# Cross attention on eight cores: one weight split moved inside round 0, and the look-ahead rows of rounds 0 and 6 spread over other steps

## The diff under test

In round 0 VectorE makes the low part of the weight behind the rows of step 5 (`TURN_AT`) in place of behind those of step 2, and steps 6 and 7 have three and two rows in place of two and three. In round 6 the first five steps have 1, 2, 2, 3, 2 rows in place of two each. The rows in all and the arithmetic stay.

```diff
-ROWS_AT = [(2, 3, 2, 2, 1, 2, 2, 3)] + [(1, 3, 2, 2, 1, 2, 2, 3)] * 4 + [(1, 3, 2, 2, 1, 2, 2, 2), (2, 2, 2, 2, 2, 0, 0, 0), (0,) * 8]
+ROWS_AT = [(2, 3, 2, 2, 1, 2, 3, 2)] + [(1, 3, 2, 2, 1, 2, 2, 3)] * 4 + [(1, 3, 2, 2, 1, 2, 2, 2), (1, 2, 2, 3, 2, 0, 0, 0), (0,) * 8]
...
                         if s == Q_OUT_AT and x + 2 < NX:
                             q_out(x + 2)
-                        if s == WQ_LO_AT and x + Q_FIRST < NX:
+                        if s == (WQ_LO_AT if x > 0 else TURN_AT) and x + Q_FIRST < NX:
                             split_wq(x + Q_FIRST)
```

## The computation

```python
q, k, v = x @ Wq + bq, ctx @ Wk + bk, ctx @ Wv + bv      # 32 query heads of 32, 8 key/value heads of 32
scores = einsum('bkgld,bksd->bkgls', q, k) / sqrt(32) + mask
out = einsum('bkgls,bksd->bkgld', softmax(scores), v)
y = out.reshape(b, l, 1024) @ Wo + bo + x
return (y - mean(y)) * rsqrt(var(y) + 1e-6) * gamma + beta
```

## The kernel as it stood

| | |
|---|---|
| time, median of 3 | 377.82 us (377.47 to 377.87) |
| profiled execution | 377.42 us, span 374.5 us on the slowest core (373.1 to 374.5) |
| PE (matmul) busy | 355.5 us, 95% |
| DVE (VectorE) busy | 298.1 us, 80% |
| POOL (GpSimd) busy | 234.5 us, 63% |
| ACT (ScalarE) busy | 204.6 us, 55% |
| chain of waits that ended last | PE 67%, DVE 18%, issue 6% |

### Profiler output for the unedited kernel

The page is one execution under the profiler, slowest core; times in us unless marked ns, Lnnn a source line. Parts: engine busy times, 40 slices in busy tenths (PEclk is TensorE's granted clock), DMA queues, the critical chain, the costliest instruction groups (busy, mean ns, idle before and its releaser), DMA issues.

```text
span 374.5 us, 5213 instructions; the slowest of 8 cores (373.1 to 374.5 us)
## 1 busy us (share of the span) xinstructions
PE 355.5 (95%) x1850; PEld 220.5 (59%) x1850; DVE 298.1 (80%) x441; ACT 204.6 (55%) x364; POOL 234.5 (63%) x93
## 2 busy tenths in 40 slices
PE   1999999999999999999999999999999999999992
PEld 1878889875465455546544654664444333578882
DVE  2586579977869997997998899797896639994984
ACT  4576494126755566665666666466764877530000
POOL 0000600001999999999999999999979849950000
PEclk9999999999999999999999999999999999999998
DMA  6999786201300310120050021002594410000131
GB/s 186 283 296 300 217 236 161 87 4 28 114 2 0 87 59 2 48 93 2 2 141 3 1 55 33 0 22 63 157 316 147 146 82 2 0 0 2 56 113 56
DMA packets 15741, 33.73 MB, mean 90 GB/s; under 512 B 3296, under 2 KB 4832, under 8 KB 15456
## 3 DMA queue, kind: packets, MB, share of 16 engines
q1 hardware_dynamic: 15712, 33.38, 30.2%
HBM read 22.75 MB, written 2.10 MB: 66 GB/s over the span
## 4 chain that ended last, share of the span: by engine, by line
PE 67%; DVE 18%; issue 6%; SPq 5%; DMA 3%; ACT 1%; DVEq 0%
PE sc_q L429 14%; PE sc_k L483 13%; PE out_misc L494 11%; PE out_misc L388 8%; DVE junk L847 8%; PE sc_q L574 4%; PE sc_k L454 3%; PE sc_k L574 3%; DMA x_raw<-xT 3%; PE out_misc L574 2%; SPq L315 2%; PE sc_q L403 2%; PE out_misc L454 2%; DVE wo_hi L897 2%; PE out_misc L507 1%
## 5 line engine op out<-in xcount | busy, mean ns | idle before, releaser
L772 POOL TENSOR_TENSOR probs<-probs 128x1024 f32<-128x1024 f32 x84 | 215.1, 2581 | 57.8 <-PE out_misc L494 52.8
L697 ACT ACTIVATE probs<-sc_k 128x512 f32<-128x512 f32 x236 | 128.3, 597 | 76.8 <-PE sc_k L483 75.6
L847 DVE CUSTOM_DVE_ANT_0 junk<-sc_q,mask_q 128x1024 bf16<-128x1024 f32 x122 | 145.9, 1219 | 30.3 <-PE sc_q L429 29.0
L483 PE MATMUL sc_k<-q_stack,k_stack 98*128 98x512 f32 x236 | 84.1, 433 | 0.5 <-ACT probs L697 0.5
L429 PE MATMUL sc_q<-k_stack,q_stack 96*128 96x512 f32 x256 | 77.4, 401 | 3.4 <-DVE row_max L847 1.4
L483 PEld LDWEIGHTS sc_k<-q_stack,k_stack 98*128 98x128 f32 x236 | 39.8, 189 | 60.3 <-ACT probs L697 53.3
L494 PE MATMUL out_misc<-probs,v_sb 128*32 128x512 f32 x512 | 68.2, 604 | 0.1
L429 PEld LDWEIGHTS sc_q<-k_stack,q_stack 96*128 96x128 f32 x256 | 45.7, 189 | 18.3 <-DVE row_max L847 6.0
L763 POOL MEMSET k_stack<- 2x8192 f32 x1 | 6.9, 6938 | 40.2 <-DVE wv_lo L825 40.2
L888 DVE TENSOR_TENSOR probs<-probs 128x1024 f32<-128x1024 f32 x14 | 26.5, 1902 | 2.9 <-PE out_misc L494 2.9
L494 PEld LDWEIGHTS out_misc<-probs,v_sb 128*32 128x32 f32 x512 | 10.1, 108 | 20.5 <-issue 20.0
(11 more groups left out here) (110 smaller groups left out, 474.5 us busy)
## 6 DMA issues: line engine op xcount, KB each, us to landing
ctx_raw<-ctxT SPq DMA_DIRECT2D x16, 256.0 KB, 9.0
wq_raw<-wq SPq DMA_DIRECT2D x8, 512.0 KB, 3.7
q_stack<-q_out_hi SPq DMA_DIRECT2D x64, 64.0 KB, 2.0
wo_raw<-wo SPq DMA_DIRECT2D x8, 512.0 KB, 10.8
x_raw<-xT SPq DMA_DIRECT2D x4, 512.0 KB, 10.8
mask_q<-mask SPq DMA_DIRECT2D x4, 512.0 KB, 10.7
q_stack<-q_out_lo SPq DMA_DIRECT2D x32, 64.0 KB, 2.0
x_res<-x_rows SPq DMA_DIRECT2D x1, 2048.0 KB, 10.3
```

The source lines that it names most:

```text
L483: nc.tensor.matmul(k_bank(x, s, h), k_stack[0:R, x, s * P:(s + 1) * P], q_stack[x % 3][0:R, h], start=True, stop=True).then_inc(k_scored, 1)
L697: nc.scalar.activation(probs[:, s, h], k_bank(x, s, h), ACT.Exp).then_inc(exp_done, 1)
L772: nc.gpsimd.tensor_tensor(flat(to)[:, cols], flat(tile)[:, cols], flat(to)[:, cols], ALU.add).then_inc(key_added, 1)
L847: nc.vector.tensor_tensor_reduce(out=(early_junk if early and r % 2 else junk[r % 2])[:], in0=sc_q[r % 2][:], in1=mask_q[:, t], scale=1.0, ...
```

## Timing with the edit

Change in run time: +0.78%.

The changed kernel takes 380.78 us (median of ten runs, 379.94 to 382.68) against 377.71 us for the kernel before in the same runs: 3.07 us more, a ratio of 1.0078 with a 95% interval of 1.0057 to 1.0098. The profiled execution takes 380.28 us with a span of 377.7 us on its slowest core.

The account below looks back on a forecast made before the run. PE was taken as the limit where the change acts, other engines mattering only where PE waits. 1.85 - 0.35 - 0.4 - 0.3 = +0.8 us on 377.82 gave 378.6 us, between 377.6 and 379.3.

Parts of the forecast that it names:

- That VectorE would be late for the next query projection, and PE would stand still: Round 0, step 6: projection needs wq_lo, whose subtraction now follows step 5's last maximum; PE stands still about 1.85 us.
- the two times that it names, 107.05 and 105.24: Round 0: the moved subtraction's end, less the 0.35 us gained, and when the projection could have started, both in us.
- no later slack took the delay up: After round 0: PE is never idle for long afterwards, so the delay of about 1.85 us stays to the end.
- That the idle time costs only itself: Round 0, wait for wq_lo: entered in the sum as 1.85 us, with no term for a lower clock.
- That the row counts of round 0 would save 0.4 us in step 1 of round 1: Taking one row from step 7, where pair sums load DVE, should remove the 0.41 us wait there.
- That one row fewer in step 0 of round 6 would save 0.3 us: DVE catches up with its pair sums, step 1's 0.41 us wait goes; 0.3 of 0.70 us idle counted as gained.
- That removing the subtraction from step 2 saves 0.35 us: Round 0, steps 2 to 4: without the subtraction delaying row maxima, PE's idle time of about 0.35 us should go.

## Afterwards

### Why the direction was right and the size wrong

The change makes the kernel 3.07 us slower (377.71 to 380.78 us); forecast was 0.8 us slower, 378.6 us. The cause of nearly all of it is the low part of the weight, which VectorE now makes behind the rows of step 5 of round 0: PE stood idle for 2.1 us waiting for it, and behind that the granted clock fell on four of eight cores. With this move alone the kernel took 380.56 us, with the row counts alone 377.77 us, against 377.19 us for the kernel before on the same chip.

- **That VectorE would be late for the next query projection, and PE would stand still: right, and a little short.** Forecast were 1.85 us (the two times that it names, 107.05 and 105.24, give 1.81); the trace shows 2.07 to 2.13. The subtraction took 2.75 us in its new place where it had taken 2.32. PE had nothing to run instead, and no later slack took the delay up: from round 1's transpose of the row maxima to round 5's the length stayed.
- **That the idle time costs only itself: this is the step that failed.** The sum took the wait at its length and nothing for a lower clock behind it. On four of eight cores the granted clock averaged 0.57 to 0.65 in the four microseconds behind it, a matmul took 0.63 us in place of 0.39, and the stretch from round 0's to round 1's transpose of the maxima took 35.5 us, against 34.0 us on the four cores that kept their clock and 32.45 before. That is 1.55 us more, as much as the rest of the delay in that stretch, and the time is that of the slowest core. With eight otherwise useless matmuls put into the idle time, and the projection starting no sooner, all eight cores of the one execution profiled kept a clock of 1.00 and took 34.0 us, and the kernel 378.41 us (a single time); so it is PE's idle time that brings the lower clock. Which cores fall was not settled: with the idle time four of eight did, and five of eight with the move alone. The Trainium skill, "TensorE: Matmul & The Clock Gate", Part 1, says that the gate has two states, set by how busy PE has been, and that its counting runs free of the kernel; the trace fits this in that the same idle time of 2.1 us was followed by the fall on some cores and not on others. The 1.55 us hold for the new row counts only. With the move alone, cores that kept their clock took 35.3 us, as PE waited there for two late maxima, and those that fell 35.35 to 35.5.
- **That the row counts of round 0 would save 0.4 us in step 1 of round 1: wrong as a cause.** With the new counts alone the 0.41 us wait stood there unchanged and round 0 to 1 took 32.4 to 32.5 us, as before. The third row only moved from behind VectorE's first pair sum to ahead of both, and the two sums, 2.48 and 2.27 us long before, then took 5.35 us one behind the other. In the changed kernel the wait is gone on all eight cores. The traces suggest, and no run tested by itself, that the delay of PE ahead of it is the reason: GpSimd ran out of work, and both pair sums together took 3.28 us on the cores that kept their clock. A smaller delay was enough, though: with the subtraction behind step 4, where PE waited only 0.7 us, the sums took 4.65 us and the wait was gone as well. The new counts have a part in it: with the old ones and the 2.1 us of idle time, the cores that kept their clock waited about 0.35 and 0.41 us and took 1.3 us longer. So the 0.4 us of the forecast came out by way of the delay, which is luck.
- **That one row fewer in step 0 of round 6 would save 0.3 us: the sign was wrong.** Round 5 to 6 took 29.8 to 29.9 us in place of 29.4 wherever the new counts were in, 0.45 us more. VectorE's second pair sum moved forward into GpSimd's last sum and took 2.27 us in place of 1.22; the maxima behind it came later, and PE waited twice, 0.35 and 0.41 us, where it had waited once, 0.41 us. That the longer pair sum is the reason is read from the trace; no run tested it by itself. The Trainium skill, "SBUF — State Buffer", section "SBUF: two separate sides", says that a VectorE instruction with two inputs from SBUF and a GpSimd instruction that reads SBUF take turns on a shared pair of ports; the trace agrees in that the same sum takes 1.2 us without GpSimd and 2.3 us beside it.
- **That removing the subtraction from step 2 saves 0.35 us: right in kind.** The 0.28 us wait is gone and 0.2 us are left of it at the transpose of round 0.

The parts add up. From the first transpose to the last, a core whose clock fell has -0.2 + 1.5 + 1.55 + 0.45 = 3.3 us, measured 219.9 less 216.6; a core that kept it 1.75 us, measured 218.3 less 216.6. The 3.07 us of the medians lie near the first; in the profiled execution the two longest cores, 377.5 and 377.7 us, are ones whose clock fell.

### What to carry to other kernels

When work of one engine is moved next to its user, compare the time at which that engine gets to it with the time at which the user wants it; here moving it one step earlier, behind step 4, ended the 2.1 us wait. Price a wait of TensorE of two microseconds, in a stretch where it is busy otherwise, at more than its length: here once for the 2.1 us and once for the slower matmuls behind it, 1.55 us. Of eight cores the slowest sets the time. A row moved off VectorE's list also moves what stands behind it: look at what that will then run beside, since a sum that takes 1.2 us alone can take 2.3 us beside GpSimd's.

### What the runs showed of the hardware

- Idle time of 2.1 us on TensorE, in a stretch where it was busy otherwise, was followed by a granted clock of about 0.6 over four microseconds on four of eight cores, and by none on the other four; at the lower level a matmul of 512 columns took 0.63 us and the next began 0.43 us behind it, at full speed 0.39 and 0.23 us. Filled with matmuls to 0.3 us, the same gap was followed by no fall on eight cores, and neither were waits of up to 0.75 us in round 0.
- A wait that the trace gives as 0.41 us can cost more. In the kernel before, step 1 of round 1, with one such wait, ended 16.50 us after the start of the projection in step 6 of round 0; without it (changed kernel, core 6) 15.74 us, and 15.8 us with the subtraction behind step 4. The difference is 0.7 to 0.76 us. A part beyond the gap may be that a row released by a maximum (1.21 us each) no longer overlaps the row ahead of it; no run shows this by itself.
